# W1 products with the weights stationary and the tokens streaming, in the expert loop of a vision tower with a mixture of experts

## The diff under test

The W1 products swap their operands: 128 columns of W1 are the stationary operand and the 128 tokens stream, so that a result has hidden units on the partitions and tokens along the free axis. Ten products of 384 columns become 30 of 128. The fp32 transposes and their PSUM bank are gone; the high and low halves are made from the SBUF tile `av`. VectorE now makes the low half ahead of the clip instead of between the two products, and ScalarE the high half ahead of the sigmoid.

```diff
@@ vector engine @@
                 ve.wait_ge(s_u, t + 1)
+                wait(ve, s_ahi, t - 1)
+                wait(ve, s_alo, t - 1)
                 ve.scalar_tensor_tensor(out=av[:, p, :], in0=sg[:, p, :], scalar=SIGMAX, in1=uu[:, p, :],
                                         op0=ALU.min, op1=ALU.mult).then_inc(s_a, 1)
 
             def low_half(t):
                 p = t % 2
                 ve.wait_ge(s_ahi, t + 1)
-                ve.scalar_tensor_tensor(out=al[:, p, :], in0=bank[6][:, 0:HID], scalar=SA / (S1 * S1),
+                ve.scalar_tensor_tensor(out=al[:, p, :], in0=av[:, p, :], scalar=SA / (S1 * S1),
                                         in1=ah[:, p, :], op0=ALU.mult, op1=ALU.subtract).then_inc(s_alo, 1)
             for t in range(-2, STEPS - 1):
-                if t + 2 < STEPS:
-                    gated(t + 2)
                 if t + 1 >= 0:
                     low_half(t + 1)
                 if t + 2 < STEPS:
+                    gated(t + 2)
                     times_sigmoid(t + 2)
@@ scalar engine @@
-                ac.wait_ge(s_at, t + 1)
-                ac.activation(ah[:, p, :], bank[6][:, 0:HID], ACT.Copy, scale=SA / (S1 * S1)).then_inc(s_ahi, 1)
+                ac.wait_ge(s_a, t + 1)
+                wait(ac, s_l2, t - 1)
+                ac.activation(ah[:, p, :], av[:, p, :], ACT.Copy, scale=SA / (S1 * S1)).then_inc(s_ahi, 1)
...
                     copy_tile(t + 3)
+                if 0 <= t + 1 < STEPS:
+                    high_half(t + 1)
                 if 0 <= t + 2 < STEPS:
                     sigmoid(t + 2)
-                if 0 <= t + 1 < STEPS:
-                    high_half(t + 1)
@@ tensor engine @@
-                for m in range(2):
-                    o = bank[1 + m + 2 * p][:, 0:HID]
-                    c = slice(HID * m, HID * (m + 1))
-                    mm(o, Ct[:, p, 0, :], W1s[:, e, 0, c], start=True, stop=False)
-                    mm(o, Ct[:, p, 2, :], W1s[:, e, 0, c], start=False, stop=False)
-                    mm(o, Ct[:, p, 0, :], W1s[:, e, 1, c], start=False, stop=False)
-                    mm(o, Ct[:, p, 1, :], W1s[:, e, 2, c], start=False, stop=False)
-                    ins = mm(o, Cb[0:67, p, :], W1s[0:67, e, 3, c], start=False, stop=True)
+                for m in range(2 * HC):
+                    o = bank[1 + m // HC + 2 * p][:, P * (m % HC):P * (m % HC + 1)]
+                    c = slice(P * m, P * (m + 1))
+                    mm(o, W1s[:, e, 0, c], Ct[:, p, 0, :], start=True, stop=False)
+                    mm(o, W1s[:, e, 0, c], Ct[:, p, 2, :], start=False, stop=False)
+                    mm(o, W1s[:, e, 1, c], Ct[:, p, 0, :], start=False, stop=False)
+                    mm(o, W1s[:, e, 2, c], Ct[:, p, 1, :], start=False, stop=False)
+                    ins = mm(o, W1s[0:67, e, 3, c], Cb[0:67, p, :], start=False, stop=True)
                 ins.then_inc(s_l1, 1)
-
-            def hidden_transposes(t):
-                pe.wait_ge(s_a, t + 1)
-                wait(pe, s_alo, t)
-                for m in range(HC):
-                    ins = pe.transpose(bank[6][:, P * m:P * (m + 1)], av[:, t % 2, P * m:P * (m + 1)], ident)
-                ins.then_inc(s_at, 1)
...
-                if 0 <= t + 1 < STEPS:
-                    hidden_transposes(t + 1)
                 if 0 <= t:
                     down(t)
```

More of the change, by code:

```diff
@@ L237, in build @@
         s_tr = sem("s_tile_transposed"); s_tc = sem("s_tile_copied"); s_l1 = sem("s_hidden"); s_sg = sem("s_sigmoid")
-        s_lin = sem("s_linear_clipped"); s_u = sem("s_gated"); s_a = sem("s_a"); s_at = sem("s_a_transposed"); s_ahi = sem("s_a_high"); s_alo = sem("s_a_low")
+        s_lin = sem("s_linear_clipped"); s_u = sem("s_gated"); s_a = sem("s_a"); s_ahi = sem("s_a_high"); s_alo = sem("s_a_low")
         s_l2 = sem("s_y"); s_y = sem("s_y_weighted"); s_sc = [sem(f"s_scattered{k}") for k in range(2)]
```

## The computation

```python
top_vals, top_idx = jax.lax.top_k(g, K)              # K = 4 of E = 16
route_w = jax.nn.softmax(top_vals, axis=-1)
comb = jnp.einsum('nke,nk->ne', onehot, w_flat)
h = jnp.einsum('nh,ech->nec', t_flat, mlp1_w) + mlp1_b   # H = 192 -> 2 * 384
a = swiglu(h)                                        # min(x_glu, 7) * sigmoid(1.702 * x_glu) * (clip(x_lin) + 1)
y = jnp.einsum('nec,ehc->neh', a, mlp2_w) + mlp2_b       # 384 -> 192
out_flat = jnp.einsum('neh,ne->nh', y, comb)
return x + out_flat.reshape(B, T, H)
```

## Where the time went without the edit

| | |
|---|---|
| time, median of 3 (lowest, highest) | 524.4 us (524.09, 534.48) |
| the profiled execution's own time, its span | 527.69 us, 525.9 us |
| busy: TensorE, VectorE, ScalarE, GpSimd | 78%, 61%, 47%, 47% |
| busy of TensorE from 300 to 500 us, granted clock there | 100%, 1.00 |
| chain that ended last: TensorE, DMA | 47%, 16% |
| first fp32 transposes of three successive steps of the loop | 402.28, 405.23, 408.22 us |
| one sigmoid product on VectorE (mean of 79) | 549 ns |

### Profiler output for the unedited kernel

How to read it: one execution, slowest core, us unless ns; L and a number is a source line. 1 busy time by engine, 2 the same in 40 slices (tenths; PEclk the granted TensorE clock), 3 DMA queues, 4 the chain that set the end, 5 groups by cost and what they waited for, 6 DMA issues and landing times.

```text
span 525.9 us, 10640 instructions
## 1 busy us (share of the span) xinstructions
PE 408.8 (78%) x2921; PEld 284.5 (54%) x2921; DVE 322.9 (61%) x898; ACT 248.8 (47%) x589; POOL 248.8 (47%) x204
## 2 busy tenths in 40 slices
PE   0455429799998898476079999999999999999930
PEld 0331106645655666232047777777777777777720
DVE  0576874548889878860046676767667676766720
ACT  0549681324644433200046665656666565666510
POOL 6787820000025556565505555555555555555450
PEclk9999999869979868699569999999999999999985
DMA  8999924500012222234123343444434444454435
GB/s 229 258 260 258 267 67 101 163 2 1 16 39 74 73 77 85 94 116 140 65 66 57 64 81 64 76 69 71 73 66 72 72 74 71 65 80 64 56 34 116
DMA packets 43281, 49.64 MB, mean 94 GB/s; under 512 B 7834, under 2 KB 34716, under 8 KB 43228
## 3 DMA queue, kind: packets, MB, share of 16 engines
q1 hardware_dynamic: 25006, 29.93, 21.9%
q0 software_dynamic: 16256, 17.38, 19.8%
q10 hardware_dynamic: 1966, 1.66, 1.3%
HBM read 29.41 MB, written 21.35 MB: 97 GB/s over the span
## 4 chain that ended last, share of the span: by engine, by line
PE 47%; DMA 16%; issue 5%; DVE 4%; POOL 3%; ACT 1%; SPq 0%; POOLq 0%; ACTq 0%; DVEq 0%
DMA xs<-R 14%; PE pair L1239 11%; PE pair L1228 5%; PE pair L1217 5%; PE pair L1221 5%; PE pair L1219 5%; PE pair L1220 5%; PE pair L1218 5%; PE pair L1200 3%; POOL xs L346 2%; DMA out<-R 1%; PE pair L1242 1%; PE pair L1080 1%; PE pair L1081 1%; DVE R L470 0%
## 5 line engine op out<-in xcount | busy, mean ns | idle before, releaser
L716 DVE TENSOR_SCALAR R<-pair 128x384 f32<-128x384 f32 x79 | 44.0, 557 | 96.5 <-PE pair L1221 96.5
L360 POOL DMA_INDIRECT out<-R x40 | 64.1, 1601 | 66.2 <-ACT R L934 66.2
L360 POOL DMA_INDIRECT acc_odd<-R x39 | 62.7, 1608 | 53.1 <-ACT R L934 53.1
L346 POOL DMA_INDIRECT xs<-R x64 | 62.6, 978 | 35.9 <-DMA xs<-R 27.4
L1239 PE MATMUL pair<-W2s,R 128*128 x711 | 71.6, 246 | 0.8 <-ACT R L934 0.8
L922 ACT ACTIVATE R<-pair 128x384 f32<-128x384 f32 x79 | 38.8, 491 | 60.3 <-PE pair L1221 60.3
L1239 PEld LDWEIGHTS pair<-W2s,R 128*128 128x128 f16 x711 | 60.5, 98 | 2.1 <-issue 1.0
L314 POOL DMA_INDIRECT R<-in_x,idx_sb x42 | 53.0, 1262 | 13.7 <-issue 12.5
L916 ACT ACTIVATE R<-pair 128x384 f16<-128x384 f16 x79 | 38.1, 483 | 36.8 <-PE pair L1200 36.8
L1221 PE MATMUL pair<-W1s,R 67*128 x158 | 52.2, 330 | 0.0
L1217 PE MATMUL pair<-W1s,R 128*128 x158 | 52.1, 330 | 0.0
(11 more groups left out here) (232 smaller groups left out, 782.4 us busy)
## 6 DMA issues: line engine op xcount, KB each, us to landing
R<-xs SPq DMA_DIRECT2D x79, 104.5 KB, 2.0
W1s<-in_m1a SPq DMA_DIRECT2D x14, 384.0 KB
W2s<-in_m SPq DMA_DIRECT2D x14, 288.0 KB
W1s<-in_m1c SPq DMA_DIRECT2D x14, 192.0 KB
acc_odd<-lz SPq DMA_DIRECT2D x17, 96.0 KB, 1.8
W1s<-W1s SPq DMA_DIRECT2D x1, 1536.0 KB, 10.1
out<-h_all SPq DMA_DIRECT2D x8, 192.0 KB
out<-acc_odd POOLq DMA_DIRECT2D x1, 1536.0 KB, 10.6
```

Of the source, the lines that this page charges most:

```text
L346: po.indirect_dma_start(out=xs, out_offset=bass.IndirectOffsetOnAxis(ap=sl_i[:, q, n:n + 1], axis=0), in_=rowb[:, q, j, :], in_offset=None ...
L360: po.indirect_dma_start(out=(out, acc_odd)[t % 2], out_offset=bass.IndirectOffsetOnAxis(ap=li, axis=0), in_=yv[:, t % 4, :], in_offset=Non ...
L716: ve.tensor_scalar(lin[:, p, :], bank[2 + 2 * p][:, 0:HID], (LIMIT + 1) * S1, (1 - LIMIT) * S1, ALU.min, ALU.max).then_inc(s_lin, 1)
```

## Expected

The prediction took a VectorE and ScalarE loop, likeliest 2.92 us a step, to replace TensorE (2.97 us before) as the limit, gaining 0.05 us a step, 4 us in all: likeliest 520 us, 8 in 10 between 508 and 533.

## Timing with the edit

New time over old: 1.313, so slower.

The changed kernel took 690.0 us (median; 682.3 to 702.6) against 531.4 us for the kernel before on the same chips. The ratio, which is formed over undisturbed runs alone, is 1.313 with a 95% interval of 1.303 to 1.322: 31% slower. The profiled execution spans 693.2 us.

A forecast was written before the change was run, and what follows sets the result against it.

The forecast's parts named there:

- The step that failed: W1 products in the expert loop: 30 of 128 columns, 0.057 us apart, take about 1.65 us, no gain if weight loads stay hidden.
- the sentence on the slower side: W1 products starting only every 0.083 us: W1 2.5 us, step 3.5 us, kernel about 565 us; slower by over 2%: 0.18.
- The loop of VectorE and ScalarE: Low half, clip, gate product, sigmoid product, high half: 2.8 to 3.0 us a step, likeliest 2.92, replacing TensorE as limit.
- the next two distances: In the VectorE loop: clip to gate product 0.60 to 0.66 us, gate product to sigmoid product 0.60 to 0.70 us.
- the removal of 0.33 us of transposes: TensorE at the step's end: fp32 transposes go, 0.33 us off, leaving about 2.65 us, or 26 us over 79 steps.

## Review

### Why the prediction was wrong

Forecast were 520 us, with 508 to 533 us as the range; measured were 690 us, 1.313 times the kernel before.

**The cause.** The change makes TensorE's sequencer the limit of the expert loop. Each W1 address depends on the expert number in a register, and each new one takes a register operation on the sequencer, 46 ns on record and 0.124 us from one to the next, in both kernels. Ten products of 384 columns needed 8 of them a step, about 1.0 us, and started 0.16 us apart, 1.63 us in all, which hid them; 30 products of 128 columns need 24, about 3.0 us, and could start 0.056 us apart, 1.7 us in all, which does not. W1 went from 1.63 us to 3.0 us a step. That this is the cause was shown from two sides: with W1's addresses made constants (always expert 0), and nothing else changed, the kernel took 520.7 us, 0.990 of the time before; and the kernel before, with its old operands and its products merely cut to 128 columns, took 694.7 us, 1.326 of it.

**The step that failed** put the 30 W1 products at 0.057 us from start to start, about 1.65 us in all, and so left W1 as long as it was; it took 3.0 us. The distance came from three tile transposes, which have no address operations. Its one condition, that weight loads stay hidden, was met: with constant addresses the pairs do start 0.056 us apart. The condition that mattered, register work between the products, stood only in the sentence on the slower side, which priced a start every 0.083 us and a kernel of 565 us. That distance was read from W2 products of 192 columns in the kernel before. They start evenly, 0.083 us apart, with an address operation for six of the nine, while the sequencer has its lead; so they did not show what the sequencer alone would allow. The measured mean is 0.10 us.

**A second term was missing.** The load of the expert number into a register stands in the same queue, between W1 and W2. Before, the sequencer came to it while W1 products were still queued for TensorE; now it has no lead, and W2 starts 0.87 us after the last W1 product, with 0.64 us of TensorE idle. With the load made twice a step grew by 0.64 us; in a variant where all addresses were computed once, ahead of the loop, the same load cost nothing (0.990 of the time before with it, 0.986 without). So it is no cost by itself, but follows from the loss of the lead.

**The account of a step**, from one of each trace: W1 +1.39 us (1.63 to 3.02), from W1's end to W2 +0.44 us (0.36 with the fp32 transposes in it before, 0.80 now), W2 and bias +0.13 us (0.83 to 0.96), tile transposes +0.05 us (0.17 to 0.22): +2.0 us. By the mean steps, 2.97 to 5.07 us, 79 steps make 166 us; the ratio of 1.313 on some 523 us makes 164 us.

**What held.** The fp32 transposes did go. The loop of VectorE and ScalarE, forecast at 2.8 to 3.0 us from its parts and likeliest 2.92, appears: once the address operations were taken away, the chain of waits ran through low half, clip, gate product, sigmoid product and high half alone, 2.87 us a step, and the kernel took 521 to 523 us, 0.986 to 0.990 of the time before, where 520 us, or 0.992, was forecast. Its parts held less well than their sum: from the low half to the clip it was 0.56 us where 0.47 was put down, and the next two distances were 0.57 and 0.59 us, just under the ranges given, so that the errors partly cancel. So the sum was near for a kernel without address operations in W1, and even without the sequencer the removal of 0.33 us of transposes would have given only 0.10 us a step. In the kernel as changed this loop does not set the pace: the low half waits up to 2.1 us for ScalarE's high half, which stands in ScalarE's order behind work that waits for TensorE.

**What the distances say of two pages.** The Trainium skill, page "TensorE: Matmul & The Clock Gate", section "Back-to-back issue gap", gives about 81 ns for streams of weight load and product at 128 columns. The trace disagrees for this kernel: 56 ns with constant addresses at a granted clock of 1.00, about 100 ns with 24 address operations among 30 products. The Trainium skill, page "Advanced Engine Details and Errata", section "Sequencer Loop", says that control instructions run in the sequencer's own code while engine instructions are queued for the engine. The trace agrees that such an operation is hidden as long as the engine has queued work (46 ns each on record in both kernels, without cost at 0.16 us a product) and shows the other side, that the product behind it is late once there is none.

### What to carry to other kernels

When an operand is addressed by a register, count the changes of address, not only the columns: cutting products into more and shorter ones multiplies register operations on the engine's sequencer and takes away the time that hid them. Here a new address took 0.124 us and a product of 128 columns 0.056 us. A start distance read from products with constant addresses, or from longer ones, does not hold for short register-addressed ones. And a load into a register that cost nothing in a loop with queued work stood in the open here, at 0.64 us a step, once the sequencer had no lead.

### What the runs showed of the hardware

- A weight load and product of 128 columns, fp16, with the weights changing, start every 0.056 us at a granted clock of 1.00, for 30 in a row.
- Address operations on TensorE's sequencer follow one another 0.124 us apart (median, in the kernel before as in the changed one), with 46 ns of each on record; consecutive products with the same address share one. A load of one number from SBUF into a register takes 0.64 us of the sequencer, with 0.30 + 0.15 + 0.02 us on record.
- In the kernel with two loads a step, TensorE idled about 1.3 us in a step and its mean granted clock was 0.81 to 0.91 in stretches of 40 us. The step was 5.7 us (median) where the nine W2 products ran at the upper level, and also where they took over 1.2 us instead of about 0.9 us: the array's clock did not set the pace there.
